# Statistics in the prologue, and the turned product, the slots and the router's choice in units of their own

### Which function is being tuned?

```python
x = x + attention(_layernorm(x), ctx_1024, ctx_1024, mask, Wq, bq, Wk, bk, Wv, bv, Wo, bo)
xf = _layernorm(x).reshape(N, d)
scores = softmax(xf @ w_gate)
weights, idx = top_k(scores, 2)
flat_e = idx.reshape(-1)
oh = one_hot(flat_e, N_EXP)
pos = (cumsum(oh, axis=0) * oh).sum(-1) - 1          # place in the expert's queue
exp_x = zeros((N_EXP, CAPACITY, d)).at[flat_e, pos].add(xf[tok])
h = einsum('ecd,edf->ecf', exp_x, c_fc); a, g = split(h, 2)
exp_out = einsum('ecf,efd->ecd', silu(a) * g, c_proj)
x = x + (exp_out[flat_e, pos] * weights).sum over the 2 choices
```

### What was edited?

The first statistics of batches 1 to 7 move to the prologue (batch 1 ahead of the first split, 2 to 4 behind it, 5 to 7 behind the second), for which mean, variance and scale get a place per batch instead of two in turn. The transpose that makes ON becomes a piece of its own at unit 3, the slots move from unit 2 to 4, and the sums that count the router's choice move from unit 12 to 13. In iteration 7 the table still stands last in unit 2.

```diff
@@ AT
-    "split 0": 7, "split 1": 0, "slots": 2, "stats1": 1, "product 0": 10, "product 1": 2,
-    "residual": 6, "normalize2": 8, "choice": 12, "gates": 15, "table": 2,
+    "split 0": 7, "split 1": 0, "slots": 4, "product 0": 10, "product 1": 2, "turn": 3,
+    "residual": 6, "normalize2": 8, "choice": 12, "counted": 13, "gates": 15, "table": 2,
@@
-        bn1 = sb("bn1", [P, TB, 6]); mv1 = sb("mv1", [P, 2, TB, 2]); rs1 = sb("rs1", [P, 2, TB])
+        bn1 = sb("bn1", [P, TB, 6]); mv1 = sb("mv1", [P, B, TB, 2]); rs1 = sb("rs1", [P, B, TB])
@@
             def stats1_of(n):
                 dve.wait_ge(x_in[n], 16)
-                stats(n, X, bn1, mv1, stats1, xn_ready)
+                if n >= 1:
+                    dve.wait_ge(stats1, TB * n)
+                for t in range(TB):
+                    link(dve.bn_stats(bn1[:, t, :], X[:, TB * n + t, :]))
+                for t in range(TB):
+                    dve.bn_aggr(mv1[:, n, t, :], bn1[:, t, :]).then_inc(stats1, 1)
@@ normalize_product(n, i)
-                if i == 1:
-                    if n >= 1:
-                        wait_misc(dve, "WO", n - 1)
-                    dve.transpose(ON[:], AVN[:].rearrange("p b i d -> p (b i d)")).then_inc(norm_done, 1)
-                    dve.wait_ge(norm_done, n + 1)
+
+            def turn_product(n):
+                if n >= 1:
+                    wait_misc(dve, "WO", n - 1)
+                dve.transpose(ON[:], AVN[:].rearrange("p b i d -> p (b i d)")).then_inc(norm_done, 1)
+                dve.wait_ge(norm_done, n + 1)
@@ route_choice(n)
+            def route_counted(n):
+
+                q = n % 2
                 if n >= 2:
                     wait_misc(dve, "PF", n - 2)
                 dve.tensor_tensor(sel[:, q], oh[:, :, 0, :], oh[:, :, 1, :], ALU.add).then_inc(sel_ready, 1)
...
@@
             for it in ITERATIONS[:-1]:
                 if it == -1:
+                    stats1_of(1)
                     split(dve, 0)
+                    for n in range(2, 5):
+                        stats1_of(n)
                     split(dve, 1)
+                    for n in range(5, B):
+                        stats1_of(n)
                 for u in range(UNITS):
                     if 0 <= it + 1 < B:
                         reduce_max(it + 1, u)
                     if u == AT["split 1"] and 0 <= it < B:
                         split_max(it, 1)
+                    if u == AT["product 1"] and 0 <= it - 1:
+                        normalize_product(it - 1, 1)
+                    if u == AT["turn"] and 0 <= it - 1:
+                        turn_product(it - 1)
                     if u == AT["slots"] and 0 <= it - 2:
                         route_slots(it - 2)
-                    if u == AT["stats1"] and 1 <= it + 3 < B:
-                        stats1_of(it + 3)
-                    if u == AT["product 1"] and 0 <= it - 1:
-                        normalize_product(it - 1, 1)
...
+                    if u == AT["LG of the last" if it == B - 1 else "counted"] and 0 <= it - 1:
+                        route_counted(it - 1)
...
             normalize_product(B - 1, 1)
+            turn_product(B - 1)
...
             route_choice(B - 1)
+            route_counted(B - 1)
```

More of the change, by code:

```diff
@@ L296, in normalize1 @@
             for t in range(TB):
-                eng.tensor_scalar(XN[:, q, t, :], X[:, TB * n + t, :], mv1[:, q, t, 0:1], rs1[:, q, t:t + 1],
+                eng.tensor_scalar(XN[:, q, t, :], X[:, TB * n + t, :], mv1[:, n, t, 0:1], rs1[:, n, t:t + 1],
                                   ALU.subtract, ALU.mult).then_inc(xn_ready, 1)
@@ L488, in layernorm1 @@
             def layernorm1(n):
-                q = n % 2
                 pool.wait_ge(stats1, TB * (n + 1))
-                pool.tensor_scalar(rs1[:, q, :], mv1[:, q, :, 1], EPS, None, ALU.add).then_inc(var1_ready, 1)
+                pool.tensor_scalar(rs1[:, n, :], mv1[:, n, :, 1], EPS, None, ALU.add).then_inc(var1_ready, 1)
                 pool.wait_ge(var1_ready, n + 1)
-                pool.tensor_tensor(rs1[:, q, :], rs1[:, q, :], mhalf[:], ALU.pow).then_inc(rs1_ready, 1)
+                pool.tensor_tensor(rs1[:, n, :], rs1[:, n, :], mhalf[:], ALU.pow).then_inc(rs1_ready, 1)
             def add_output_bias(n):
@@ L991, in _, with stats2_of @@
             link.n = 0
[L993 to L997, removed]
-                if n >= 1:
[L999 to L1003, removed]
             def stats1_of(n):
                 dve.wait_ge(x_in[n], 16)
-                stats(n, X, bn1, mv1, stats1, xn_ready)
+                if n >= 1:
[4 more added lines that the diff above has]
+                    dve.bn_aggr(mv1[:, n, t, :], bn1[:, t, :]).then_inc(stats1, 1)
+            def stats2_of(n):
+                if n >= 2:
+                    dve.wait_ge(rows_ready, TB * (n - 1))
+                if n >= 1:
+                    dve.wait_ge(stats2, TB * n)
+                for t in range(TB):
+                    link(dve.bn_stats(bn2[:, t, :], X[:, TB * n + t, :]))
+                for t in range(TB):
+                    dve.bn_aggr(mv2[:, n % 2, t, :], bn2[:, t, :]).then_inc(stats2, 1)
             def bias_columns():
@@ L1093, in residual @@
                 dve.wait_ge(xmid_ready, n + 1)
-                stats(n, X, bn2, mv2, stats2, rows_ready)
+                stats2_of(n)
             def route_choice(n):
```

### What did one profiled run look like?

The page is one execution under the profiler, slowest core; times in us unless marked ns, Lnnn a source line. Parts: engine busy times, 40 slices in busy tenths (PEclk is TensorE's granted clock), DMA queues, the critical chain, the costliest instruction groups (busy, mean ns, idle before and its releaser), DMA issues.

```text
span 486.0 us, 8302 instructions
## 1 busy us (share of the span) xinstructions
PE 389.5 (80%) x2218; PEld 257.8 (53%) x2219; DVE 262.5 (54%) x684; ACT 171.9 (35%) x336; POOL 177.6 (37%) x179
## 2 busy tenths in 40 slices
PE   0647798996969979695868799679999999999970
PEld 0524455664645656453535466457666566656640
DVE  3638566686987969688687546223323232323220
ACT  1430638463654726453354252112221212121210
POOL 5542333322743717352213315213323232323231
PEclk9977889898988989798898689889999999999996
DMA  7499194938749193580405513533232333233420
GB/s 230 152 196 147 38 207 159 207 115 161 213 120 227 50 185 112 128 160 33 140 10 179 187 42 77 109 77 40 51 58 36 60 43 57 43 57 44 61 44 4
DMA packets 65430, 51.75 MB, mean 106 GB/s; under 512 B 11880, under 2 KB 62328, under 8 KB 65400
## 3 DMA queue, kind: packets, MB, share of 16 engines
q1 hardware_dynamic: 57224, 42.36, 38.0%
q0 software_dynamic: 7008, 8.43, 10.3%
q10 hardware_dynamic: 1168, 0.59, 0.5%
HBM read 32.89 MB, written 19.06 MB: 107 GB/s over the span
## 4 chain that ended last, share of the span: by engine, by line
DMA 31%; DVE 25%; PE 24%; issue 10%; SPq 4%; ACT 2%; POOL 1%; ACTq 1%; POOLq 1%; DVEq 0%
DMA out<-CTt,GG 26%; DVE NEG L1043 7%; PE bank L803 5%; PE bank L769 4%; PE bank L868 3%; PE bank L839 3%; PE bank L852 2%; PE bank L776 2%; DVE bn L1001 2%; PE bank L918 2%; DVE AVT L1062 2%; DMA wf<-qparts_d 1%; DVE AVN L1065 1%; DVE ON L1070 1%; DVE R L1079 1%
## 5 line engine op out<-in xcount | busy, mean ns | idle before, releaser
L918 PE MATMUL bank<-wf,XN 128*128 x304 | 108.1, 498 | 1.6 <-DVE CTt L1268 1.0
L571 POOL DMA_INDIRECT out<-CTt,GG x38 | 58.9, 1551 | 133.5 <-DMA out<-CTt,GG 108.5
L1043 DVE TENSOR_REDUCE NEG<-bank 128x2 f32<-128x512 f32 x128 | 83.4, 682 | 42.0 <-PE bank L839 41.2
L670 ACT ACTIVATE PR<-bank 128x512 f32<-128x512 f32 x128 | 73.0, 593 | 80.1 <-PE bank L852 68.6
L918 PEld LDWEIGHTS bank<-wf,XN 128*128 128x128 f32 x304 | 55.5, 194 | 34.7 <-issue 8.2
L839 PE MATMUL bank<-KS,wf 99*128 99x256 bf16 x256 | 52.0, 288 | 22.4 <-DVE NEG L1043 15.1
L1261 DVE TENSOR_TENSOR QF<-bank,KF 128x384 f32<-128x384 f32 x38 | 21.2, 557 | 73.3 <-PE bank L918 72.7
L711 ACT ACTIVATE XTt<-bank 128x384 f32<-128x384 f32 x38 | 18.7, 492 | 117.0 <-PE bank L931 117.0
L938 PE MATMUL bank<-wp,XTt 128*128 x228 | 58.3, 394 | 0.7 <-ACT XTt L711 0.7
L852 PE MATMUL bank<-wf,KS 102*128 102x256 bf16 x256 | 49.7, 278 | 6.0 <-ACT PR L670 5.6
L521 POOL DMA_INDIRECT slots<-R,slot x32 | 32.5, 1015 | 43.6 <-DVE slot L1146 32.0
(11 more groups left out here) (160 smaller groups left out, 503.3 us busy)
## 6 DMA issues: line engine op xcount, KB each, us to landing
wf<-in_L_ffn_c_fc SPq DMA_DIRECT2D x8, 768.0 KB, 6.2
XG<-slots SPq DMA_DIRECT2D x40, 128.0 KB, 2.7
kparts_d<-KP SPq DMA_DIRECT2D x8, 384.0 KB, 2.5
qparts_d<-QP SPq DMA_DIRECT2D x8, 384.0 KB, 2.6
KS<-kparts_d SPq DMA_DIRECT2D x8, 384.0 KB
KS<-kparts_d SPq DMA_DIRECT2D x24, 128.0 KB
wf<-qparts_d SPq DMA_DIRECT2D x8, 384.0 KB
wf<-qparts_d SPq DMA_DIRECT2D x24, 128.0 KB
```

The source lines that it names most:

```text
L571: pool.indirect_dma_start(out_rows, bass.IndirectOffsetOnAxis(ap=GG[:, u, 1:2].bitcast(U32), axis=0), Y[:, u, :], None, bounds_check=last_ ...
L670: act.activation(PR[:, s % NPROB, :], STB[s % 2][:], ACT.Exp).then_inc(exp_done, 1)
L918: ins = pe.matmul(bank[2 + 2 * u + g][:, 0:FF], XTG[:, u, k, :], wf[:, bass.ds(off + (k * 2 + g) * FF, FF)], start=k == 0, stop=k == KC - 1)
L1043: dve.tensor_reduce(NEG[:, n % 2, t, 2 * hp:2 * hp + 2], MXB[m % 2][:].rearrange("p (i s) -> p i s", i=2), AX.X, ALU.max, negate=True).the ...
```

### How long did it take before?

| what | value |
|---|---|
| time, median of 3 runs (range) | 487.96 us (487.74 to 491.83) |
| the profiled execution's own time | 487.79 us |
| its span in the trace | 486.0 us |
| granted TensorE clock, mean | 0.917 |
| busy PE / DVE / ACT / POOL | 80% / 54% / 35% / 37% |
| chain that ended last: DMA / DVE / PE / issue | 31% / 25% / 24% / 10% |

### Did it help?

The edit saved 1.2% of the run time.

| | before | after |
|---|---|---|
| time, median (range) | 488.08 us (487.74 to 491.83), 4 runs | 483.68 us (482.15 to 484.05), 4 runs |
| ratio after/before, 95% interval | | 0.9882 (0.9838 to 0.9925) |
| the profiled execution's own time, its span | 487.79 us, 486.0 us | 483.55 us, 481.8 us |
| granted TensorE clock, mean | 0.917 | 0.915 |
| chain that ended last: DMA / DVE / PE / issue | 31 / 25 / 24 / 10% | 32 / 15 / 33 / 10% |

The kernel is 1.2% faster.

What follows compares the result with a forecast made beforehand. TensorE and VectorE form one pipeline, with TensorE waiting for VectorE to deliver ON. Iterations 1 to 6 give -8.6 us, the prologue -1.1, iteration 7's table +3: -6.7 us, so 481.3 us, range 475.5 to 487.0.

Steps and rivals of the forecast that it cites:

- Iterations 2 to 6 were to give 8.1 us: Wait for ON ahead of the output projection: about 2.2 us saved in iterations 2 to 4, 1 in 5, 0.5 in 6.
- The step that named GpSimd: Slots ahead of ON: part of their 2.7 us is contention with GpSimd, some 1 us of which falls on the product.
- The reduction that came ahead of the turn: VectorE's order before ON: one reduction, about 0.65 us, comes ahead of the turn in place of the slots.
- The statistics were to give about 1.1 us: VectorE ahead of ON: removing the first statistics, 0.88 us and their aggregation, saves about 1.1 us.
- The prologue and iteration 1 were to give 1.6 us: One statistics step leaves the prologue's first row of reductions, 1.1 us; iteration 1 gains 0.5 us.
- Iteration 7 was to lose 3 us to the table ahead of the turn: Iteration 7: the table between product and turn starts the projection about 3 us later, less the slots ahead.
- The tail behind it only shifts: Behind iteration 7's projection: the tail moves in time, with no gain or loss of its own priced.
- the router's choice, priced at nothing: Units 12 and 13: doing the router's choice in two pieces was expected to gain or cost nothing.

### Why was the prediction right, and where its sum was not?

The forecast was 481.3 us, 6.7 us faster; measured were 483.7 us, 4.4 us faster. The direction and the mechanism held: VectorE's work ahead of the turned product ON kept TensorE waiting for its output projection, and the change took it away. **The main cause of the gain is that the slots no longer stand ahead of ON.** Moving the slots alone gave a ratio of 0.9875 to the kernel before, the whole change 0.9882, and TensorE's idle time between the output projections of iterations 1 and 6 fell from 27.0 us to 17.6 and 17.4 us; moving the statistics alone left it at 27.0 us. (The slots are VectorE's short piece that works out each token's place in its expert's queue.) By these numbers the rest of the change nets nothing. What its later turn and its table ahead of the turn cost shows where the turn is put back directly behind the product, with the table behind it: the changed kernel then took 478.2 us. That the sum came within 2.4 us is partly luck: its terms were off by up to 3.5 us, in both directions.

- **Iterations 2 to 6 were to give 8.1 us**; the lead grew by 10.1 us between the output projections of iterations 1 and 6 (2.3, 2.2, 3.0, 1.7 and 1.0 us in turn, where 2.2, 2.2, 2.2, 1.0 and 0.5 us were forecast). The step that named GpSimd, that part of the slots' time was contention with it, was right in kind: the slots took 2.7 us because two of their instructions, on 4 elements each, took 0.95 and 1.07 us while GpSimd worked; they take 0.17 and 0.16 us behind the turn, and the same ahead of it when GpSimd's neighbouring work was cut short (the kernel before then took 477.7 us). But it was mis-sized: about 1 us was to fall on the product instead, and the product's multiplication grew only from 0.43 to 0.63 us. The reduction that came ahead of the turn was priced right, at 0.65 us: with the turn back directly behind the product each wait for ON fell from 1.20 to 0.60 us.
- **The statistics were to give about 1.1 us wherever they stood ahead of ON.** By themselves they did not: moved alone, the kernel took 486.0 us (0.9964) and each wait for ON stayed as long, 3.0 us in iterations 2 to 5, because the slots behind them ended when GpSimd's instruction ended, early or late. With the slots out of the way they count in the profiles: putting them back cost the changed kernel 4.1 us between iterations 1 and 6, and over three such pairs of kernels TensorE's idle time there is 1.4 to 3.4 us longer with them. Part of that is again GpSimd's: in the two iterations with the longest waits the product's multiplication took 1.03 and 1.42 us. The times come near to separating only the first pair (485.4 against 483.7 us, with intervals of the ratios that just meet). The sum added two terms that depend on one another.
- **The prologue and iteration 1 were to give 1.6 us**; the profile has the changed kernel 1.3 us behind there. Over the eight other kernels with the statistics in the prologue, iteration 1's projection starts between 83.9 and 85.1 us, against 84.3 us before, and with the slots alone moved, which changes nothing ahead of iteration 2, it started at 81.2 us. So no gain shows within the spread.
- **Iteration 7 was to lose 3 us to the table ahead of the turn**; it lost 1.8 us until its projection. With the table behind the turn the way from the projection of iteration 6 took 24.1 instead of 28.0 us, and the kernel 480.0 us.
- **"The tail behind it only shifts" is the step that failed.** Between the last two output projections 3.5 us more were lost (17.5 us before, 21.0 us after). The slots, now behind the turn, release GpSimd's four scatters (the indirect DMAs that write rows to the experts' places) later, and in iterations 6 and 7 GpSimd's order has these ahead of the second normalization, which makes the rows R for the router. Before, GpSimd was done with them 2.66 us ahead of the statistics that the normalization needs; now the scatters of iteration 7 end at 254.74 us and those statistics were ready at 253.65 us: 1 us lost. The other 2.6 us go with TensorE's clock behind it: the granted clock is 0.70 there instead of 0.97, sixteen attention products take 1.94 us instead of 1.07 us, and TensorE's busy time grows by 3.1 us for the same work.

That the scatters are the lever is shown: with the slots of iteration 7 ahead of the product again that stretch is 17.4 to 17.8 us, in each of three kernels tried; in every profiled kernel with the slots behind, it is 19.6 to 25.3 us, longest (25.2 and 25.3 us) where the table stands between the turn and the slots, so that the projection comes early and the scatters stay late. The clock goes along with it: from R to the next projection the granted clock is 0.97 to 1.00 and the time 8.8 us in all six kernels with the slots ahead, 0.63 to 0.81 and 9.9 to 14.7 us in all eight with them behind. In the kernel with the turn directly behind the product, turning GpSimd's order alone cut TensorE's wait for R from 7.1 to 0.6 us, but the scatters then held the first expert block for 4.1 us. That TensorE's idling ahead of its projection costs the time behind R is not borne out: 36 needless products in that wait made the projection run in 1.99 instead of 3.78 us, and the kernel took 483.9 us where the changed one took 483.7 us, for the rows R came no earlier (TensorE then waited 3.2 instead of 0.9 us for them); and with the table behind the turn and the slots ahead, TensorE also waited 2.9 us for ON and ran the projection in 3.78 us, and the granted clock behind R was 1.00.

On the clock, the Trainium skill says in "TensorE: Matmul & The Clock Gate", Part 1, that the two states of TensorE's clock are 1.2 and 2.4 GHz. The trace agrees, and shows no other: the same sixteen products take 1.07 us or 1.94 us, with mixtures only where a change falls within them.

On the slots, the Trainium skill says in "SBUF — State Buffer", Who interferes with whom, that VectorE and GpSimd share a pair of SBUF ports as an exclusive lock, which an instruction of VectorE in a 2-port mode needs, or one with two SBUF inputs beside a GpSimd instruction that reads the SBUF. The trace agrees: the held instructions end 0.02 to 0.03 us after GpSimd's, and reductions from PSUM beside the same GpSimd instructions keep their 0.69 us. One of the two held instructions has two SBUF inputs; which mode the other ran in, no run here shows.

What stays open: why the lower clock holds for most of the way from R to the next projection in one kernel and not in another (waits of 0.6 us for R went with 0.81, of 0.7 us with 0.97, so the wait alone does not say); what dividing the router's choice, priced at nothing, is worth, where medians and ratios disagree; and what the statistics are worth once turn and slots are placed best, where the medians say 4 us and the ratios can't tell.

The best version found, with the turn directly behind the product, the table behind it, and iteration 7's slots ahead of the product, took 474.5 us, 0.9751 (0.9705 to 0.9798) of the kernel before.

### What carries over to other kernels?

A short instruction that takes a microsecond may be waiting for something: look at what the neighbouring engine does in that time before pricing it, and don't add up gains on one wait until each has been shown to end it. When a piece of work moves, follow the engine that it releases, in that engine's own order: a saving in every iteration can be paid back in the few iterations whose order differs. Look at the last iteration by itself: of the 3.5 us that it lost here behind its projection, only 0.7 us were made up before the end.

### What did the hardware show that was not expected?

- Two VectorE instructions on 4 elements per partition took 0.95 and 1.07 us beside GpSimd's 1.16 us instructions, and 0.17 and 0.16 us without; the slots lost 1.2 to 1.7 us to it in each of iterations 2 to 5 of the kernel before.
- One kernel's executions differ, and their mean granted clocks with them: with the slots alone moved, one execution took 476.0 us at 0.936 and another 481.9 us at 0.910. The clock does not account for all of it, since two more took 476.8 and 480.7 us, both at 0.926.
